# Plain loads and engine additions in place of accumulating transfers at the end of a mixture-of-experts layer

## The diff under test

The accumulating DMAs stay only for the first choices of the late pairs. Everything else of the two tables is loaded plainly by SyncE into buffers that are no longer used (`w_raw`, `h_rows`, `kept_weights`). GpSimd adds the first choices of the 12 front pairs, VectorE the second choices of all 16; for a late pair VectorE also waits between its addition of the unit's output and this one.

```diff
+                for i in range(3):
+                    sp.wait_ge(sent[i], sent_upto(TILES + (i - TILES) % 3))
+                sp.wait_ge(down_ready, AFTER_TILES)
+                for g, pairs in enumerate(TOTALS):
+                    b = slice(2 * pairs[0], 2 * pairs[-1] + 2)
+                    if pairs[0] < FIRST_TILE:
+                        sp.dma_start(first_rows[:, b, :], first_results[:, b, :]).then_inc(h_loaded[g + 1], 16)
+                    sp.dma_start(second_rows(b), second_results[:, b, :]).then_inc(h_loaded[g + 1], 16)
...
                         dve.wait_ge(down_read, n)
-                        dve.wait_ge(total_loaded[total_of[pair_of(n)]], 32)
-                        dve.tensor_tensor(pair, src, pair, ALU.add).then_inc(down_read, 1)
+                        dve.wait_ge(total_loaded[total_of[pair_of(n)]], 16)
+                        step_of_route(dve.tensor_tensor(pair, src, pair, ALU.add))
+                        add_second(pair_of(n)).then_inc(down_read, 1)
+                def add_second(pair):
+                    b = slice(2 * pair, 2 * pair + 2)
+                    dve.wait_ge(h_loaded[total_of[pair] + 1], 48 if pair < FIRST_TILE else 32)
+                    return dve.tensor_tensor(acc[:, b, :], acc[:, b, :], second_rows(b), ALU.add)
+                def add_front(pair):
+                    if pair < FIRST_TILE:
+                        dve.wait_ge(first_added, pair + 1)
+                        own[0] += 1
+                        added_at[pair] = own[0]
+                        add_second(pair).then_inc(route, 1)
...
                     for pair in pairs:
-                        moments(pair)
+                        add_front(pair)
+                        if pair > pairs[0]:
+                            moments(pair - 1)
+                    if pairs:
+                        moments(pairs[-1])
...
-                add_results(0, 0)
-                add_results(0, 1)
-                for g in range(len(TOTALS)):
-                    add_results(1, g)
-                    if g + 2 < len(TOTALS):
-                        add_results(0, g + 2)
+                add_results(1)
...
+                def add_first(pair):
+                    b = slice(2 * pair, 2 * pair + 2)
+                    pool.wait_ge(h_loaded[total_of[pair] + 1], 48)
+                    pool.tensor_tensor(acc[:, b, :], acc[:, b, :], first_rows[:, b, :], ALU.add).then_inc(first_added, 1)
+                AHEAD = 6
+                for pair in range(AHEAD):
+                    add_first(pair)
+                for pair in range(0, PAIRS, 2):
+                    for ahead in range(pair + AHEAD, min(pair + AHEAD + 2, BEFORE)):
+                        add_first(ahead)
                     root(pair)
-                root(PAIRS - 2)
```

More of the change, by code:

```diff
@@ L1086, in phase_b @@
         total_of = {pair: g for g, pairs in enumerate(TOTALS) for pair in pairs}
-        total_loaded = [sem(f"total_loaded{g}") for g in range(len(TOTALS))]
+        total_loaded = {1: sem("total_loaded")}
+        first_added = sem("first_added")
         act_turned, half_lo_done = sem("act_turned"), sem("half_lo_done")
@@ L1099, in raw_of, with second_rows @@
             return [kept["weights"][:, k, :] for k in range(3)] if use == 0 else raws[(use - 1) % 3]
+        def second_rows(b):
+            if b.stop <= 2 * BEFORE:
+                return rows_of(b)[:, :, 0:D]
+            behind = spent[:, WC:WC + (B - 2 * BEFORE) * D].rearrange("p (b d) -> p b d", d=D)
+            return behind[:, b.start - 2 * BEFORE:b.stop - 2 * BEFORE, :]
         FIRST_TILE, AFTER_TILES = BEFORE, BEFORE + TILES
@@ L1125, in up_at @@
             return 2 * k + 2
+        first_rows = w_raw[:, :, :, :].rearrange("p i k n -> p (i k n)")[:, 0:2 * BEFORE * D].rearrange("p (b d) -> p b d", d=D)
         first_results, second_results = (scratch["results"][i * P * B:(i + 1) * P * B, :].rearrange("(p b) d -> p b d", p=P) for i in range(2))
@@ L1639, in read_down @@
                         dve.wait_ge(down_read, n)
-                        dve.wait_ge(total_loaded[total_of[pair_of(n)]], 32)
-                        dve.tensor_tensor(pair, src, pair, ALU.add).then_inc(down_read, 1)
+                        dve.wait_ge(total_loaded[total_of[pair_of(n)]], 16)
+                        step_of_route(dve.tensor_tensor(pair, src, pair, ALU.add))
+                        add_second(pair_of(n)).then_inc(down_read, 1)
+                added_at = {}
+                def add_second(pair):
[8 more added lines that the diff above has]
+                        add_second(pair).then_inc(route, 1)
                 def moments(pair):
                     if pair < FIRST_TILE:
-                        dve.wait_ge(total_loaded[total_of[pair]], 32)
+                        dve.wait_ge(route, added_at[pair])
                     else:
@@ L1788, in _, with add_results @@
                 pool.wait_ge(loaded, 16 * 4)
-                def add_results(which, g):
+                def add_results(g):
                     b = slice(2 * TOTALS[g][0], 2 * TOTALS[g][-1] + 2)
-                    if which == 1:
-                        pool.wait_ge(total_loaded[g], 16)
-                    pool.dma_start(acc[:, b, :], (first_results, second_results)[which][:, b, :], accum_op=ALU.add).then_inc(total_loaded[g], 16)
-                add_results(0, 0)
-                add_results(0, 1)
-                for g in range(len(TOTALS)):
-                    add_results(1, g)
-                    if g + 2 < len(TOTALS):
-                        add_results(0, g + 2)
+                    pool.dma_start(acc[:, b, :], first_results[:, b, :], accum_op=ALU.add).then_inc(total_loaded[g], 16)
+                add_results(1)
                 def root(pair):
@@ L1813, in root @@
                     pool.tensor_tensor(shift[:, n], neg_mean[:, n], rstd[:, n], ALU.mult).then_inc(rstd_b_done, 1)
-                for pair in range(0, PAIRS - 2, 2):
+                def add_first(pair):
[8 more added lines that the diff above has]
+                        add_first(ahead)
                     root(pair)
-                root(PAIRS - 2)
 def decoder(nc, t, out):
```

## The computation

```python
x = _layernorm(x + attn(x))
x = _layernorm(x + cross_attn(ctx, ctx, x))
# the last layer; X is 32 x 128 tokens of 256 channels
X = X + ctx @ wo
h2 = rmsnorm(X, norm2_w)
topw, topi = top_k(softmax(h2 @ router_w), 2)      # two of 8 experts
shared = swiglu(h2, sh_gate, sh_up, sh_down)
spec = sum over the two chosen experts of weight * swiglu(h2, e_gate, e_up, e_down)
x = _layernorm(x + X + shared + spec)
```

## The kernel as it stood

| what | value |
|---|---|
| median of 3 runs | 1156.62 us (1156.61 to 1157.02) |
| profiled execution, its time / its span | 1158.03 / 1156.2 us |
| busy: PE, DVE, ACT, POOL | 92%, 69%, 55%, 36% |
| last scatter landed, GpSimd's first accumulating DMA | 1094.96, 1095.25 us |
| last ACT normalisation ends | 1150.2 us |
| POOL addition 128x512 f32 (line 935, first phase) | 1286 ns each |
| POOL root of two pairs (lines 1808 to 1813) | 273 + 194 + 1038 + 201 ns |

### One profiled run, no edit

One profiled execution on the slowest core, in us unless ns is written; L12 is line 12 of the kernel. 1 busy time (PEld: TensorE's weight loads), 2 busy tenths in 40 slices (PEclk: granted clock), 3 DMA queues, 4 the chain that ended last, 5 costly groups with the idle time before them and its releaser, 6 DMA issues. The chain is left out here.

```text
span 1156.2 us, 32282 instructions
## 1 busy us (share of the span) xinstructions
PE 1063.3 (92%) x12782; PEld 995.6 (86%) x12782; DVE 802.1 (69%) x1387; ACT 640.0 (55%) x1337; POOL 418.9 (36%) x483
## 2 busy tenths in 40 slices
PE   3789999999999999999965988999999999999980
PEld 2678889989889989898865887999999999999980
DVE  1577777778778777788646632477778878878544
ACT  1245456555555555566544222367777777877525
POOL 4144333344334344334201467403332333222324
PEclk9899999999999999999986979999999999999995
DMA  7585454445554444441215422346988888776197
GB/s 207 100 182 114 82 109 107 116 104 102 130 111 89 108 104 69 93 69 37 93 38 167 163 89 92 120 152 228 318 252 274 270 284 275 249 267 219 40 210 219
DMA packets 288022, 174.90 MB, mean 151 GB/s; under 512 B 220001, under 2 KB 254433, under 8 KB 286657
## 3 DMA queue, kind: packets, MB, share of 16 engines
q1 hardware_dynamic: 276640, 141.05, 44.5%
q0 software_dynamic: 9648, 29.30, 9.4%
q10 hardware_dynamic: 1584, 2.49, 0.6%
HBM read 129.87 MB, written 52.30 MB: 158 GB/s over the span
## 5 line engine op out<-in xcount | busy, mean ns | idle before, releaser
L1775 POOL DMA_INDIRECT results_scratch<-kept_late,slot_meta x71 | 87.1, 1227 | 252.3 <-ACT kept_late L1385 241.5
L1620 DVE TENSOR_TENSOR prod<-kept_weights,up 128x512 f32<-128x512 f32 (+1 forms) x112 | 71.7, 641 | 75.4 <-ACT kept_weights L1360 32.3
L684 ACT ACTIVATE p3t<-psum 128x512 f32<-128x512 f32 x128 | 68.8, 595 | 89.4 <-PE psum L533 89.4
L1360 ACT ACTIVATE kept_weights<-gate 128x512 f32<-128x512 f32 (+1 forms) x112 | 62.5, 558 | 56.8 <-PE gate L1267 20.9
L1367 ACT ACTIVATE act_hi<-prod 128x512 fp32r<-128x512 f32 x94 | 59.3, 631 | 61.0 <-DVE prod L1620 41.4
L1343 ACT ACTIVATE we_hi<-w_raw 128x1024 fp32r<-128x1024 f32 x81 | 85.8, 1059 | 5.7 <-PE down L1289 5.7
L855 DVE TENSOR_REDUCE max<-psum 128x16 f32<-128x2048 f32 x32 | 73.3, 2292 | 18.2 <-PE psum L519 18.2
L374 PE MATMUL psum<-kept_room,x_hi 128*128 128x512 f32 (+1 forms) x256 | 63.0, 370 | 18.4 <-POOL x_lo L931 18.4
L1629 DVE TENSOR_TENSOR act_lo<-prod,act_hi 128x512 fp32r<-128x512 f32 x94 | 64.5, 686 | 11.9 <-ACT act_hi L1367 8.4
L935 POOL TENSOR_TENSOR ctx_lo<-ctx_t,ctx_hi 128x512 fp32r<-128x512 f32 x16 | 20.6, 1286 | 140.4 <-ACT ctx_hi L594 140.4
L1351 ACT ACTIVATE tok_hi<-turned,norm 128x256 fp32r<-128x256 f32 (+1 forms) x112 | 45.1, 454 | 37.7 <-PE turned L1244 27.3
(11 more groups left out here) (314 smaller groups left out, 3408.1 us busy)
## 6 DMA issues: line engine op xcount, KB each, us to landing
w_raw<-in_w_gate SPq DMA_DIRECT2D x27, 512.0 KB
w_raw<-in_w_up SPq DMA_DIRECT2D x27, 512.0 KB
w_raw<-in_w_down SPq DMA_DIRECT2D x27, 512.0 KB
slots_scratch<-in_empty SPq DMA_DIRECT2D x35, 258.0 KB, 3.6
kept_weights<-slots_scratch SPq DMA_DIRECT2D x31, 258.0 KB
raw_gate<-in_w_gate SPq DMA_DIRECT2D x13, 512.0 KB
h_rows<-in_w_up SPq DMA_DIRECT2D x13, 512.0 KB
h_rows<-in_w_down SPq DMA_DIRECT2D x13, 512.0 KB
```

The lines of the kernel that those rows point to most:

```text
L684: act.activation(p3t[:, a, 4 * j:4 * j + 4, :], bank[f"s3t_{a}"][:, 512 * j:512 * (j + 1)].rearrange("p (h n) -> p h n", h=4), ACT.Exp)\
L1360: act.activation(used(silu[:, h, :], n), used(gate[h][:, :], n), ACT.Silu).then_inc(silu_done, 1)
L1620: dve.tensor_tensor(used(prod[:, h, :], n), used(silu[:, h, :], n), used(up[h][:, :], n), ALU.mult).then_inc(prod_done, 1)
L1775: pool.indirect_dma_start(out=scratch["results"], out_offset=bass.IndirectOffsetOnAxis(ap=slot_meta[:, i % METAS, j, 0:1].bitcast(I32), ax ...
```

## A guess before measuring

Accumulating transfers were taken to set the pace at the kernel's end. VectorE ending 1.0 to 1.5 us earlier plus 0.8 us at ScalarE, about 2.0 us off 1156.6, gave 1154.6 us, range 1151.8 to 1158.0 us.

## Timing with the edit

New time over old: 1.0037, so close to no change.

The kernel became slower. Over 19 runs of each, the median went from 1156.68 to 1161.27 us, a ratio of 1.0037 with a 95% interval of 1.0023 to 1.0051, which is 2.7 to 5.9 us more. The profiled execution after took 1165.82 us (span 1164.0 us). It is among the slowest of its kernel, and it reaches the changed part 1.8 us later than the profiled execution before. So the traces are compared here from one common point: the start of VectorE's last `tok_lo`, the last unit's input, at 1109.36 us before and 1111.14 us after. From there VectorE's last statistics end 36.3 us later before and 42.4 us later after, and the span ends 46.8 and 52.9 us later. The 6.1 us are all lost by VectorE; behind it nothing is lost or won.

What follows compares the result with a forecast made beforehand.

Steps and rivals of the forecast that it cites:

- the price of VectorE's 16 additions: At the kernel's end, VectorE's 16 more additions of 128x512 were to cost 0.61 us each, 9.8 us.
- mostly run ahead in time it spent waiting: GpSimd's 12 additions, about 1.29 us each, were to fit its former waits and stay ahead of VectorE.
- the sum: Gains at the kernel's end: VectorE 1.0 to 1.5 us earlier plus 0.8 us at ScalarE, about 2.0 us.
- the way to the other side: GpSimd's and VectorE's additions slow each other, or loads come late: 3 to 4 us back, about 1158.5 us; slower 0.18.
- 11.2 us of waits of VectorE: VectorE's four late waits, for accumulating transfers and TensorE's last product, were all to go, saving 11.2 us.
- The late pairs' own accumulation: The one accumulation left, 1 MB, was to be in by 1112.8 us, where VectorE wants it.
- 25 us from 1093 us: DMA time for the remaining accumulation and plain loads, about 19.4 + 5.1 us, all landed near 1120 us.
- the rates: DMA speeds at the kernel's end: some 204 GB/s for accumulating transfers, some 378 GB/s for plain ones.
- a gain of 0.8 us: ScalarE, fed evenly, was to end 3.8 us behind VectorE instead of 4.6 us, gaining another 0.8 us.
- the 10.2 us of the forecast: VectorE's 16 additions, 9.8 us, plus about 0.4 us for four waits for its own result.

## Looking back

### Why the prediction was wrong

**The main cause.** The change was forecast to save about 2.0 us and cost about 4.6 us (1156.68 to 1161.27 us). VectorE additions and subtractions with both operands in SBUF take 0.69 us alone, and up to 1.78 us while GpSimd makes an addition that reads SBUF too. The change gives GpSimd 12 such additions of 128x512 and VectorE 16, in the same stretch at the end. With GpSimd's cut to one column, VectorE's additions fell from 17.2 to 10.6 us, its `act_lo` subtractions from 6.1 to 4.8 us, and the kernel to 0.9982 of the kernel before, 1154.6 us on its scale (interval of the ratio 0.9966 to 0.9999). The 7.9 us of hold-ups, 6.4 us of the kernel's time, turned a gain of about 2 us into a loss.

**The step that failed** is the price of VectorE's 16 additions: 0.61 us each, 9.8 us in all, with nothing for what GpSimd does beside them. The reason given was that "GpSimd's 12 additions, about 1.29 us each, mostly run ahead in time it spent waiting, and should stay ahead of VectorE". They stayed ahead of it, pair by pair, but did not run ahead in time: only two of the 12 were made before 1115 us, as GpSimd then waited 9.8 us for the loads of the next pairs (first and second choices together), and the other ten fell into the stretch of VectorE's. There the hold-ups moved VectorE's end by 7.2 us, where the sum had 0. The collision itself was named as the way to the other side, with 3 to 4 us and a chance of 0.18. It was mis-sized by half and thought unlikely. The rows of before had no pair of such instructions on both engines at once in this stretch, so the price of 0.61 us for an addition was right only for an idle GpSimd.

**What was right.** (VectorE's end is counted in both traces from the start of its last `tok_lo`, the last unit's input, since the two executions reach it 1.8 us apart.) The transfers stopped being the limit: 11.2 us of waits of VectorE, on accumulating transfers and on TensorE's last product, fell to 0.2 us. The late pairs' own accumulation was in by the time they wanted it. The loads were issued from 1096.8 us, and the DMA engines had gone quiet by 1123 us: 26 us, where 25 us from 1093 us were forecast. So the rates were right and the start was set too early, since the last scatter had landed only at 1094.96 us in the trace before. No wait of VectorE shows it. The extra additions cost about what was priced once nothing disturbed them: with one-column additions VectorE ended 1.1 us earlier than before (35.2 against 36.3 us behind that point), where 1.0 to 1.5 us were forecast. That kernel's 1154.6 us is also the predicted time, and that is in part luck: its trace shows 1.1 us of gain and not 2, and the interval of its ratio runs from 1152.7 to 1156.6 us.

**What was off in size.** ScalarE was to end 3.8 us behind VectorE where it had ended 4.6 us behind by the forecast, a gain of 0.8 us. Counted to the end of VectorE's last statistics, it was 4.5 us before, 4.3 us after, and 4.3 us with one-column additions, a gain of 0.2 us. The last four pairs need no addition in the closing pass; VectorE gives their statistics at 0.92 us a pair, faster than ScalarE's 1.01 us, and the backlog builds again: in the kernel after ScalarE's last eight pairs ran without a pause for 8.10 us.

**Where the gain in transfers went.** Of the 11.2 us of removed waits, the 16 additions and their waits took back about 10.1 us by themselves (11.2 less the 1.1 us that were left with one-column additions), close to the 10.2 us of the forecast, and the hold-ups put VectorE's end 7.2 us later (42.4 against 35.2 us). TensorE passed the delay on: it waited once for 7.1 us for VectorE's addition, where before it had waited 3.7 us in two pieces.

To VectorE, GpSimd's help was worth nearly nothing. With all 28 additions on VectorE, it ended 42.1 us behind the start of its last `tok_lo`, against 42.4 us with 12 of them on GpSimd. An addition costs VectorE 0.61 us when it makes it itself, and about 0.66 us (7.9 / 12) in hold-ups when GpSimd does. The timed ratio with all on VectorE was 1.0060 (1.0037 to 1.0083) against 1.0037 (1.0023 to 1.0051), so whether the help saves a little time stays open. Keeping the first choices in accumulating transfers, with only the second loaded plainly and no arithmetic on GpSimd, brought the kernel back to that of before (ratio 1.0000, 0.9986 to 1.0014), and no further, because one load then came 2.14 us late.

### What to carry to other kernels

Before giving GpSimd elementwise work in the shadow of VectorE, look at what VectorE runs at that time: if both of its operands are in SBUF, the help can cost VectorE about as much as doing the work itself, as it did here (0.66 against 0.61 us an addition). In these traces it cost nothing where VectorE read one operand only, or one from PSUM. An experiment that keeps the order and the loads and shrinks GpSimd's instructions tells this cost from that of the loads and of the added work. A move of data that is cheaper in transfer time is worth only the waits that it removes, less the arithmetic that it hands to the engine that waited.

### What the runs showed of the hardware

While GpSimd added tiles from SBUF, VectorE's 128x512 f32 instructions with two SBUF operands took up to 1.78 us in place of 0.69 us. GpSimd's own additions took 1.70 to 1.75 us where such an instruction of VectorE was there before them, and 1.26 to 1.30 us otherwise. The order of arrival decides: at 1115.19 us GpSimd's addition came first and kept its 1.29 us, and VectorE's, 0.05 us behind it, took 1.78 us. It was held up 1.09 us, nearly the whole of that addition. Instructions with one operand in PSUM (0.65 to 0.68 us) and statistics of one operand (0.72 us for two) were not held up under the same kind of additions.

The Trainium skill, "SBUF — State Buffer", section "Who interferes with whom", says that a VectorE instruction with two SBUF inputs contends with a GpSimd instruction that reads SBUF, while one with at most one SBUF input (outside certain fast modes) does not. It calls the ports that the two engines share an exclusive lock, and says, of VectorE's fast modes, that whoever issues first has them for the whole instruction. This case's traces agree with who contends: 1.78 against 0.69 us with two SBUF operands, and 0.65 us for the product with `up` in PSUM. Under 128x512 additions they agree with the lock as well (1.09 us held up out of 1.29 us).

It goes both ways, and even short GpSimd instructions are held up. With all additions on VectorE, the longest instruction of a root (128x4 elements) took 1.54 us once, and 1.04 us otherwise (timeline of GpSimd):

```profile
1117.83 1.04 POOL L1855 TENSOR_TENSOR rstd_b<-var_eps_b,half_power_b 128x4 f32<-128x4 f32 x1
...
1127.36 1.54 POOL L1855 TENSOR_TENSOR rstd_b<-var_eps_b,half_power_b 128x4 f32<-128x4 f32 x1
```

The second began at 1127.36 us, 0.05 us after an addition of VectorE (1127.31 us, 0.69 us). The first began while VectorE was idle; the `act_lo` subtraction that VectorE started under it, at 1118.41 us, took its usual 0.69 us. Two additions of VectorE that began under such an instruction, at 1137.62 and 1141.86 us, took 0.66 us each. So a GpSimd instruction of four elements did not hold VectorE up as one of 512 does, though it ran longer than 1 us, and a lock for the whole instruction is not what these rows show for it.
